# Two heads in each 32-row block: queries and keys without padding between heads, separated by a 0/1 scale column

### Which function is being tuned?

```python
# layer 0: query = layer_norm(x), key = value = ctx
q = query.reshape(N, Lq, 16, 16); k = key.reshape(N, Lk, 16, 16); v = value.reshape(N, Lk, 16, 16)
scores = einsum('nqhd,nkhd->nhqk', q, k)
out = einsum('nhqk,nkhd->nqhd', softmax(scores), v).reshape(N, Lq, 256)
return out @ W_out.T + b_out
# layer 1: x = layer_norm(x)
q = (x @ q_w + q_b).reshape(b, n, 16, 16)
kv = (context @ kv_w + kv_b).reshape(b, s, 2, 16, 16)
attn = einsum('bnhd,bshd->bhns', q, kv[:, :, 0]) * 16 ** -0.5
attn = softmax(where(context_mask, -inf, attn))
return einsum('bhns,bshd->bnhd', attn, kv[:, :, 1]).reshape(b, n, 256) @ proj_w + proj_b
```

### What was edited?

Heads are put in another order (`head_at`), so that of two neighbouring tiles one holds the even and the other the odd halves of the same 128 transposed or projected rows: the data of one head lies in rows 0 to 15 of its 32, that of its neighbour in rows 16 to 31. TensorE makes each pair of tiles once, and ScalarE evicts it twice, each time with a column that is 1 in the rows of one head and 0 in those of the other. The row of the maximum moves to the half without data. The zeroed tile and its memset are gone. Weights of V, the output projections and layer 0's ctx are permuted ahead of the launch.

```diff
-Q_PER_GROUP, X_BANKS_FREE = (2, HG), (NG - 1, NG // 2)
+Q_PER_GROUP, X_BANKS_FREE = (2, HG), (NG // 2, NG // 2)
...
-        fill += [("K", g, c) for c in range(HG)] + [("V", g, t) for t in range(TG)]
+        fill += [("K", g, c) for c in range(KD)] + [("V", g, t) for t in range(TG)]
...
-            sp.wait_ge(tr_done, 2 * NG)
+            sp.wait_ge(ld_mm, NG)
             sp.dma_start(wA[:, 0:6, :, :], wA1_in.rearrange("w (k p) m -> p w k m", p=P)).then_inc(wA1_loaded, 16)
...
-            pool.wait_ge(wo_mm, NG)
-            nc.gpsimd.memset(wA_f[:, 0:8 * KD * D], 0.0).then_inc(pads_zero, 1)
...
+            q0 = ATT[0]["q"].rearrange("p (c s) t -> p c s t", s=2)
             for g in range(NG):
                 act.wait_ge(tr_done, NG + g + 1)
-                for c in range(0, HG, 2):
-                    at = HG * (g % 2) + c
-                    nc.scalar.activation(ATT[0]["q"][:, c:c + 2, tok(g)], ps[:, at:at + 2, :], ACT.Copy).then_inc(q_done[0], 1)
+                for half in range(2):
+                    nc.scalar.activation(q0[:, :, half, tok(g)], pair(g), ACT.Identity, bias=0.0,
+                                         scale=cols[:, C_HALF + half:C_HALF + half + 1]).then_inc(q_done[0], 1)
...
-                    act.wait_ge(k1_mm, HG * g + c + 1)
-                    nc.scalar.activation(ATT[1]["k"][c][:, tok(g)], ps[:, c, :], ACT.Identity, bias=cols[:, C_KB + c:C_KB + c + 1]).then_inc(k1_done, 1)
+                    act.wait_ge(k1_mm, KD * g + c // 2 + 1)
+                    nc.scalar.activation(ATT[1]["k"][c][:, tok(g)], ps[:, 2 * (g % 2) + c // 2, :], ACT.Identity, bias=cols[:, C_KB + c:C_KB + c + 1],
+                                         scale=cols[:, C_HALF + c % 2:C_HALF + c % 2 + 1]).then_inc(k1_done, 1)
...
             for g in range(NG):
-                if g < 2:
-                    pe.wait_ge(resid[0], 2 * g + 2)
-                else:
-                    pe.wait_ge(q_done[0], 2 * (g - 1))
+                pe.wait_ge(resid[0], g + 1)
                 pe.wait_ge(ln_done, NG + g + 1)
-                for c in range(HG):
-                    for t in range(TG):
-                        last = nc.tensor.transpose(ps[:, HG * (g % 2) + c, t * P:(t + 1) * P],
-                                                   xn_pad[:, g % 2, t, 4 * c:4 * c + 4, :].rearrange("p h e -> p (h e)"), ident[:, :])
-                last.then_inc(tr_done, 1)
+                transposes(1, g)
...
-                    if a:
-                        pe.wait_ge(k1_done, HG * (a - 1) + t + 1)
-                    padded(a, t, qk_w[:, :, 1], ctxT, t, k1_mm)
+                    if a >= 2:
+                        pe.wait_ge(k1_done, HG * (a - 2) + 2 * t + 2)
+                    heads(a, t, qk_w[:, :, 1], ctxT, 2 * (a % 2) + t, k1_mm)
...
-                pe.wait_ge(xnT_done, 2 * NG + (2 if g < 2 else NG))
-                for c in range(HG):
-                    if g % 2:
-                        pe.wait_ge(q_done[1], HG * (g - 1) + c + 1)
-                    padded(g, c, qk_w[:, :, 0], xn4T, HG * (g // 2) + c, q1_mm)
+                pe.wait_ge(xnT_done, 2 * NG + g + 1)
+                for c in range(KD):
+                    heads(g, c, qk_w[:, :, 0], xn4T, 2 * g + c, q1_mm)
                     if g >= 2:
                         if g == 2 and c == 0:
                             pe.wait_ge(mask_placed, 16 * H)
-                        at = HG * (g - 2) + c
-                        attention(1, proj_w, list(ORDER)[at * EARLY // 8:(at + 1) * EARLY // 8])
+                        at = KD * (g - 2) + c
+                        attention(1, proj_w, list(ORDER)[at * EARLY // 4:(at + 1) * EARLY // 4])
```

More of the change, by code:

```diff
@@ L32 @@
 (C_BXF, C_BGXF, C_BGAF, C_AF, C_BXB, C_BGXB, C_BGAB, C_AB, C_BOF, C_BOB, C_BU, C_BG, C_LNG, C_LNB) = range(0, 28, 2)
-C_QB, C_KB = 28, 32
-NCOL = 36
+C_QB, C_KB, C_HALF = 28, 32, 36
+NCOL = 38
 R_LD, R_WOUT, R_D, R_V, R_PROJ = range(5)
@@ L50, in quantile_place, with data_row, max_row, mask_row_of @@
     return n - low, float(np.float32(q - np.float32(low)))
-R_MAX = DH
-R_MASK = DH + 1
 MASKED = -1e30
+def data_row(hg):
+    return DH * (hg % 2)
+def max_row(hg):
+    return DH - data_row(hg)
+def mask_row_of(hg):
+    return max_row(hg) + 1
+def head_at(hg, j):
+    return 8 * (hg // 2) + 2 * j + hg % 2
 X_BANKS, Y_BANKS, Z_BANKS = (0, 1, 2), (3, 4, 5), (6, 7)
@@ L217, in decoder @@
         wA_f = wA[:, :, :, :].rearrange("p w k m -> p (w k m)")
-        xn_pad = wA_f[:, 0:8 * KD * D].rearrange("p (b t h e) -> p b t h e", b=2, t=TG, h=H)
         ATT = []
@@ L248, in decoder @@
         ctxT, xn4T = feat(7), feat(7)
-        qk_w = wB[:, 0:2048].rearrange("p (k w c m) -> p k w c m", k=KD, w=2, c=HG)
+        qk_w = wB[:, 0:1024].rearrange("p (k w m) -> p k w m", k=KD, w=2)
         v_w = wB[:, 2048:2560].rearrange("p (k m) -> p k m", k=KD)
@@ L286, in decoder @@
         v0_loaded, k0_loaded, ctxT_loaded = (sem(n) for n in ("v0_loaded", "k0_loaded", "ctxT_loaded"))
-        pads_zero, m_zero, mask_placed = sem("pads_zero"), sem("m_zero"), sem("mask_placed")
+        m_zero, mask_placed = sem("m_zero"), sem("mask_placed")
         q_done, k1_done = [sem(f"q_done{n}") for n in (0, 1)], sem("k1_done")
@@ L352, in _ @@
             sp.wait_ge(dn_mm, NG)
-            sp.dma_start(qk_w.rearrange("p k w c m -> p k (w c m)"), qk_in.rearrange("(k p) m -> p k m", p=P)).then_inc(att1_w_loaded, 16)
+            sp.dma_start(qk_w.rearrange("p k w m -> p k (w m)"), qk_in.rearrange("(k p) m -> p k m", p=P)).then_inc(att1_w_loaded, 16)
             sp.dma_start(v_w, vw_in.rearrange("(k p) m -> p k m", p=P)).then_inc(att1_w_loaded, 16)
@@ L439, in _ @@
                 for j in range(4):
-                    r = HP * j + R_MASK
+                    r = HP * j + mask_row_of(c)
                     pool.dma_start(ATT[1]["k"][c][r:r + 1, :], mask_row).then_inc(mask_placed, 16)
@@ L596, in _ @@
                 for c in range(HG):
-                    act.wait_ge(q1_mm, HG * g + c + 1)
-                    nc.scalar.activation(ATT[1]["q"][:, c, tok(g)], ps[:, HG * (g // 2) + c, :], ACT.Identity,
-                                         bias=cols[:, C_QB + c:C_QB + c + 1]).then_inc(q_done[1], 1)
+                    act.wait_ge(q1_mm, KD * g + c // 2 + 1)
+                    nc.scalar.activation(ATT[1]["q"][:, c, tok(g)], ps[:, 2 * g + c // 2, :], ACT.Identity, bias=cols[:, C_QB + c:C_QB + c + 1],
+                                         scale=cols[:, C_HALF + c % 2:C_HALF + c % 2 + 1]).then_inc(q_done[1], 1)
             attention(1)
@@ L659, in ln_scale @@
                 dve.wait_ge(ln_rstd, n * NG + g + 1)
[L660 to L663, removed]
                 for t in range(TG * g, TG * (g + 1)):
-                    if n == 1:
-                        dst, src = xn_pad[:, g % 2, t % TG, :, 0:DH], x[:, t, :].rearrange("p (h d) -> p h d", h=H)
-                    else:
-                        dst, src = xn[:, t, :], x[:, t, :]
-                    last = nc.vector.tensor_scalar(dst, src, mv[:, t, 0:1], rstd[:, t:t + 1], ALU.subtract, ALU.mult)
+                    last = nc.vector.tensor_scalar(xn[:, t, :], x[:, t, :], mv[:, t, 0:1], rstd[:, t:t + 1], ALU.subtract, ALU.mult)
                 last.then_inc(ln_done, 1)
@@ L764, in attention @@
                             dve.wait_ge(s["z_filled"], ORDER["MT", b - 1, h // 8][0] + 1)
-                        nc.vector.tensor_reduce(A["m"][:, h // 8, :, h // 4 % 2, HP * (h % 4) + R_MAX], ps[:, bank, :].rearrange("p (q k) -> p q k", q=2),
+                        nc.vector.tensor_reduce(A["m"][:, h // 8, :, h // 4 % 2, HP * (h % 4) + max_row(h // 4)], ps[:, bank, :].rearrange("p (q k) -> p q k", q=2),
                                                 AX.X, ALU.max, negate=True).then_inc(s["P1_done"], 1)
@@ L1381, in _, with heads @@
                     last.then_inc(loc_mm, 1)
-            def padded(g, c, w, src, bank, done):
+            def heads(g, c, w, src, bank, done):
                 for k in range(KD):
-                    last = nc.tensor.matmul(ps[:, bank, :], w[:, k, c, :], src[:, k, tok(g)], start=(k == 0), stop=(k == KD - 1))
+                    last = nc.tensor.matmul(ps[:, bank, :], w[:, k, c * P:(c + 1) * P], src[:, k, tok(g)], start=(k == 0), stop=(k == KD - 1))
                 last.then_inc(done, 1)
@@ L1542, in chunks, with by_head, values, half_of @@
         return v.reshape(-1, P).T
-    def padded(v, ones=None, masked=None):
-        heads = np.zeros((v.shape[0], H, HP), np.float32)
-        heads[:, :, 0:DH] = v.reshape(v.shape[0], H, DH)
-        if ones is not None:
-            heads[:, :, ones] = 1.0
-        if masked is not None:
-            heads[:, :, masked] = MASKED
-        return heads.reshape(v.shape[0], H * HP)
+    order = [head_at(hg, j) for hg in range(HG) for j in range(4)]
+    def by_head(v, axis):
+        heads = np.stack(np.split(v, H, axis=axis))[order]
+        return np.concatenate(list(heads), axis=axis)
+    def values(v):
```

(35 more changed lines are left out.)

### Where does the old version spend its time?

The page is one execution under the profiler, slowest core; times in us unless marked ns, Lnnn a source line. Parts: engine busy times, 40 slices in busy tenths (PEclk is TensorE's granted clock), DMA queues, the critical chain, the costliest instruction groups (busy, mean ns, idle before and its releaser), DMA issues.

```text
span 931.2 us, 13221 instructions
## 1 busy us (share of the span) xinstructions
PE 836.1 (90%) x5426; PEld 528.8 (57%) x5429; DVE 479.3 (51%) x1031; ACT 371.4 (40%) x603; POOL 146.9 (16%) x155
## 2 busy tenths in 40 slices
PE   5999998999999789999679999999999999972936
PEld 3444357766666564447554767785466666651415
DVE  5032978677777311221221413256267777656775
ACT  3445833265665431110014211212246565643653
POOL 4930012131000100000014010032013214130000
PEclk9999989699999999999899999999999999986977
DMA  9000451000000100000013000000000000000002
GB/s 322 14 0 1 152 200 56 23 2 2 2 1 1 57 35 1 0 1 0 1 55 105 0 1 1 1 7 0 1 13 2 1 2 2 1 1 1 1 1 91
DMA packets 15901, 26.94 MB, mean 29 GB/s; under 512 B 1120, under 2 KB 12000, under 8 KB 15072
## 3 DMA queue, kind: packets, MB, share of 16 engines
q1 hardware_dynamic: 15328, 25.94, 7.9%
q0 software_dynamic: 512, 0.13, 0.1%
HBM read 23.88 MB, written 2.10 MB: 28 GB/s over the span
## 4 chain that ended last, share of the span: by engine, by line
PE 81%; DVE 11%; ACT 3%; issue 2%; POOL 1%; DMA 0%; DVEq 0%; SPq 0%; another core or an unknown queue 0%; ACTq 0%; POOLq 0%
PE ps L1279 12%; PE ps L1191 11%; PE ps L1345 9%; PE ps L1290 6%; PE ps L1386 6%; PE ps L1201 6%; PE ps L1274 6%; PE ps L1368 5%; PE ps L1306 3%; PE ps L1184 2%; PE ps L1284 2%; PE ps L1234 2%; DVE stats L651 2%; PE ps L1529 2%; PE ps L1511 2%
## 5 line engine op out<-in xcount | busy, mean ns | idle before, releaser
L765 DVE TENSOR_REDUCE arena<-ps 128x2 f32<-128x512 f32 x256 | 165.2, 686 | 89.0 <-PE ps L1274 88.6
L533 ACT ACTIVATE xn<-ps 128x512 f32<-128x512 f32 x256 | 138.6, 597 | 113.2 <-PE ps L1279 113.2
L1274 PE MATMUL ps<-arena 32*128 32x256 f32 x896 | 149.3, 415 | 1.6 <-DVE arena L765 1.5
L1279 PE MATMUL ps<-arena 32*128 32x256 f32 x896 | 129.9, 406 | 0.0
L1191 PE MATMUL ps<-arena,wA 128*128 128x512 f32 x256 | 113.9, 605 | 1.4 <-ACT arena L508 1.4
L1274 PEld LDWEIGHTS ps<-arena 32*128 32x128 f32 x896 | 99.2, 192 | 12.5 <-DVE arena L765 7.0
L1279 PEld LDWEIGHTS ps<-arena 32*128 32x128 f32 x896 | 86.1, 188 | 30.7 <-ACT xn L533 20.5
L1191 PEld LDWEIGHTS ps<-arena,wA 128*128 128x128 f32 x256 | 49.7, 196 | 62.4 <-issue 60.7
L1345 PE MATMUL ps<-arena,wB 128*128 128x512 f32 x192 | 82.6, 592 | 0.0
L1290 PE MATMUL ps<-xn,arena 128*32 128x256 f32 x1024 | 69.1, 388 | 1.8 <-ACT arena L542 1.8
L384 POOL TENSOR_SCALAR rstd<-mv 128x4 f32<-128x4 f32 x24 | 6.4, 265 | 391.4 <-DVE mv L655 391.4
(11 more groups left out here) (230 smaller groups left out, 1211.4 us busy)
## 6 DMA issues: line engine op xcount, KB each, us to landing
arena<-in_ctx_k SPq DMA_DIRECT2D x2, 2048.0 KB, 7.5
arena<-in_ctx_v SPq DMA_DIRECT2D x2, 2048.0 KB, 12.6
x<-in_x SPq DMA_DIRECT2D x4, 512.0 KB, 6.0
wA<-in_w_rglru SPq DMA_DIRECT2D x1, 2048.0 KB, 12.1
arena<-in_ctx_T SPq DMA_DIRECT2D x1, 2048.0 KB, 7.5
xn<-in_w SPq DMA_DIRECT2D x2, 1024.0 KB, 6.9
out_x<-x SPq DMA_DIRECT2D x4, 512.0 KB, 3.5
wB<-in_w_gate_up SPq DMA_DIRECT2D x1, 1536.0 KB, 11.3
```

The costliest lines, as they stand in the source:

```text
L533: nc.scalar.activation(probs[:, u % 2, :, h % 4, :], ps[:, bank, :].rearrange("p (k q) -> p k q", k=2), ACT.Exp, scale=DH ** -0.5 if n els ...
L765: nc.vector.tensor_reduce(A["m"][:, h // 8, :, h // 4 % 2, HP * (h % 4) + R_MAX], ps[:, bank, :].rearrange("p (q k) -> p q k", q=2), AX.X, ...
L1274: last = nc.tensor.matmul(ps[:, bank, qt * S:(qt + 1) * S], q[:, qt * P:(qt + 1) * P], k, start=True, stop=True)
L1279: last = nc.tensor.matmul(ps[:, bank, kt * S:(kt + 1) * S], k[:, kt * P:(kt + 1) * P], q, start=True, stop=True)
```

### How fast was the old version?

| what | before |
|---|---|
| median of 3 runs | 930.87 us (928.48 to 930.9) |
| the profiled execution: its own time, its span | 933.13 us, 931.2 us |
| TensorE matmul busy | 836.1 us (90%) |
| VectorE, ScalarE, GpSimd busy | 479.3, 371.4, 146.9 us |
| share of the chain that ended last: TensorE, VectorE, ScalarE | 81%, 11%, 3% |
| `L1386` matmul (K and Q projections), 128 instructions | 61.5 us busy |
| granted TensorE clock, mean of 160 to 187 us | 0.68 of full |
| granted TensorE clock, mean of 187 to 300 us | 1.00 of full |

### Did it help?

The kernel now needs 3.6% less time.

The changed kernel took 896.1 us (median of 4 runs, 894.88 to 898.95) against 929.85 us before (4 runs): a ratio of 0.9642, 95% interval 0.9614 to 0.9671, or 33.75 us less. The profiled execution took 894.88 us, with a span of 893.1 us.

What follows compares the result with a forecast made beforehand. The prediction took TensorE to bound the kernel at two of the three places touched, with VectorE setting layer 0's pace. Savings of 12 + 19 + 0.9, about 32 us, took 930.9 to 899 us, range 892 to 907.

Steps and rivals of the forecast that it cites:

- Middle stage: Middle stage, TensorE-bound: dropping 8 of 16 K tiles saves 13.8 us, less 1.5 us given back; 12 us.
- Giving back 1.5 us: Middle stage: 1.5 us returned for scan steps where a V tile alone is too short to cover VectorE's round trip.
- Query stage: Query stage: halved projections 7 us, earlier start 1 us, four slots instead of eight 12 us, less 1 us; 19 us.
- a start one group earlier: Query stage: the first projections no longer wait for the second transposed group; 1 us saved.
- the 1 us that I gave back for the row maxima: Query stage: VectorE's row maxima are pressed together, costing 1 us where the full attention begins.
- Layer 0: Layer 0: VectorE's scaling sets the pace; the last group's transposes, 16 in 1.94 us, become 8, saving 0.9 us.
- Evictions: ScalarE's evictions: same in number and size, ScalarE mostly idle there; no saving or cost counted.
- The clock as the main risk: Both attentions: half-clock stretches may spread, 75 us more at half speed costing 37 us, ending at 936 us; slower 0.01.

Runs made afterwards that it cites:

- everything twice: Changed kernel with layer 0's transposes, K tiles and Q tiles made twice, score jobs in eight slots: 930.97 us, ratio 1.0009 to the kernel before.
- late load: Changed kernel with the load of the state-space weights again waiting for layer 0's transposes: 897.68 us, ratio 0.9667 to the kernel before.

### Why was the prediction right, and where a term was off?

I forecast 899 us (892 to 907) and the kernel took 896.1, so both the direction and the size held. The terms, each against its stage in the profiled executions:

- **Middle stage, 12 us forecast.** In this stage K and V projections are laid between the dependent steps of the scan. I took 8 K tiles of 1.72 us each off and gave back 1.5 us for scan steps with only a V tile behind them. The tiles were right: with the K tiles computed twice and all else as changed, the stage took 13.3 us more and the kernel 911.3 us instead of 896.1. Giving back 1.5 us was wrong: a step of 0.79 us and a V tile of 0.86 to 0.96 cover VectorE's round trip, and the chain of waits shows no gap. The stage shrank by 14.7 us in the traces; 1.4 of these are the clock, as the first K tile took 3.09 us before and 1.72 after.
- **Query stage, 19 us forecast.** I had halved projections of groups 0 and 1, a start one group earlier, and four slots (a projection with the score jobs behind it) instead of eight at 3.0 us each, less 1 us for crowded row maxima. It gave 20.6 us (1.3 ahead of the first projection, 19.3 from there on). That a slot costs the same with three score jobs as with one was the point that made this stage worth more than its eight dropped projections: with all projections computed twice but the jobs in four slots the kernel took 911.6 us, with eight slots 919.0. Of the 1 us that I gave back for the row maxima 0.6 came: behind the last slot the chain waits for three maxima (1.89 us) where it waited for two (1.29). What I had not counted is a wait of 1.1 us ahead of the projections of group 2, for the transposed group 3, which went as well.
- **Layer 0, 0.9 us forecast. This step failed.** I had VectorE set the pace, with only the last group's transposes behind it, 16 in 1.94 us before and half as long with 8. The 8 took 1.94 us as well, since the granted clock was at half when they ran. So from the first transpose to the first score job both kernels took 10.4 us, and the step gave nothing. The first score jobs also ran at half clock, and from there to the first transposed maxima the changed kernel took 11.8 us instead of 9.1: the stage lost 2.7 us. Both kernels reached that point at the same time, 167.3 and 167.4 us, because the changed one was 2.6 us ahead when its transposes began, by a stretch of half clock in unchanged code that of these two only the profiled execution of before had. In all five profiled kernels with 8 transposes a group the way from the first transpose to the first transposed maxima took 22.2 us; in the two with the transposes made twice it took 20.6 and 20.3, as the clock stayed at full until 161 to 163 us but for 3 us in one of them; the kernel before took 19.5. Fewer transposes left TensorE idler ahead of the attention, and the slower clock took more than they gave. In the time of the whole kernel this can't be seen: with the transposes made twice it took 896.9 us.
- **Evictions.** I had ScalarE's evictions unchanged in number and size, which they were; but they grew by 87 to 88 ns each with the scale column. The chain of waits did not pass through them.
- **The clock as the main risk.** It did move, but cost less than 3 us in the stage where it moved most (9.1 us before, 11.8 after, from the first score job to the first transposed maxima).

The three stages together gave 13.3 + 20.6 - 2.7 = 31.2 us against the forecast's 32. That the sum came so near is in part luck: two terms were too small, by 1.3 and 1.6 us, and one too large, by 3.6. The other 6.8 us between the two profiled executions are not the change's work: 2.8 lie in unchanged code, 4.0 in two stretches where the clock was at half in the execution of before and at full in that of after. Of the 33.75 us by medians 2.5 are thus not placed.

The main cause is TensorE work taken off a chain that ran on TensorE: 8 K tiles and 8 Q tiles of 1.72 us each (27.5 us), and four slots of 1.2 us that disappeared with the Q tiles (5 us). When this work and layer 0's transposes were put back, with everything else as changed, the kernel took 931.0 us against 930.2 before, a ratio of 1.0009 (0.9991 to 1.0027).

### What carries over to other kernels?

Padding that only serves a layout can be moved from the matmul to the eviction: if the eviction's engine has room, one projection evicted twice with a 0/1 column is much cheaper (87 ns more for each eviction here) than two projections (1.72 us each). Where small jobs on different row groups are laid between large matmuls, count the slots and not the jobs (here up to three jobs a slot cost the same). And work removed from TensorE where it waits for another engine anyway may be paid back by the clock, so look at the granted clock of the stage behind it.

### What did the hardware show that I had not expected?

The clock fell to half with the lighter TensorE and not with the load of the state-space weights, which ran at full share of the DMA engines at that moment: with that load moved back behind the transposes it still fell near 149 us, with the transposes twice it held, but for 3 us from 153 us on, until about 163. In the changed kernel TensorE idles for 3.18 us between the transposes of groups 1 and 2, and its clock falls within that idle time:

```profile
147.18 1.06 PE L1193 MATMUL ps<-ident,xn 128*128 128x128 f32 x8 [1.00 <-DVE xn L678]
151.43 1.94 PE L1193 MATMUL ps<-ident,xn 128*128 128x128 f32 x8 [3.18 <-DVE xn L678]
```

The same 8 transposes take 1.06 us ahead of it and 1.94 behind it. In five profiled kernels with this idle time the clock fell within it. In the two with the transposes made twice the idle time is 2.3 us, and the clock did not fall in it:

```profile
151.54 5.43 PE L1193 MATMUL ps<-ident,xn 128*128 128x128 f32 x32 [2.32 <-DVE xn L678]
```

Doubling the transposes both shortens the idle time and adds work ahead of it, so no run shows which of the two holds the clock. The clock came back near 180 us in the kernel before and in the changed one, although TensorE was busy in most of the time between. Why it fell near 164 us in the kernel before, where no idle time had been over 1.3 us in that stage, stays open.

A second such stretch lies in unchanged code and is chance. From about 117 us on, for 3 to 7 us, the clock was at half in the profiled executions of the kernel before, of the K tiles twice, of the Q tiles twice with four slots and of everything twice. It was at full in those of the changed kernel, of the transposes twice, of the Q tiles twice with eight slots and of the late load, although six of these kernels differ from the changed one only in what comes later. The 32 matmuls there took 16.91 us in the kernel before and 14.46 in the changed one. That is most of the 2.6 us by which the changed kernel was ahead when its transposes began, and one profile of each kernel would have put it down to the change. A third stretch like it is the first K tile of the middle stage: it took 3.1 us in the kernel before, with the transposes twice and with everything twice, and 1.72 us in the other five.
